# Full attentions leave their sum in place, the expert blocks add it, and TensorE multiplies constants at the seams

## The edit

In the full attentions the scaled input plus the projected output is written over `c.A` and no longer into a tile of its own, and it is not added to `c.X` there. The expert phases of layer 0 add it to `c.X`, one sequence in each of their first 16 steps, on VectorE. TensorE gets products of constants (an identity with 512 columns of the mask, bf16), whose results nobody reads: at the start, in the first bodies and at the end of attention phases, at the end of the routing, and at the start and the end of expert phases. They are 404 in all: 98 in each attention with `n > 0` and 26 at the end of each of the three attentions, 36 at the end of the routing, 10 at the start of each of four expert phases and 18 at the end of three.

```diff
+def idle_products(nc, c, ps, count):
+
+    for _ in range(count):
+        nc.tensor.matmul(ps, c.idb[:, :], c.mask[:, 0:512], start=True, stop=True)
...
-        self.add_steps = ph.chain("add_steps", 2 if self.kind.full else 1)
+        self.add_steps = ph.chain("add_steps", 1)
...
-        a1 = ph.sb("a1", [P, 2, D])
...
             def stream(g, k):

-                return a1[:, k, :] if run_of(g).kind.full else x_of(g)[:, k, :]
+                return c.A[:, 2 * (g % SEQS) + k, :] if run_of(g).kind.full else x_of(g)[:, k, :]
...
                     for k in range(2):
-                        ins = nc.vector.scalar_tensor_tensor(a1[:, k, :], c.A[:, 2 * s + k, :],
-                                                             run.f.keep[:, s % KEPT, k:k + 1], y[:, k, :], ALU.mult, ALU.add)
+                        n = c.A[:, 2 * s + k, :]
+                        ins = nc.vector.scalar_tensor_tensor(n, n, run.f.keep[:, s % KEPT, k:k + 1], y[:, k, :],
+                                                             ALU.mult, ALU.add)
                     add_steps.step(ins)
-                    dve.wait_ge(add_steps.sem, add_steps.so_far(s))
-                    add_steps.step(nc.vector.scalar_tensor_tensor(x, a1[:, :, :], 0.5, x, ALU.mult, ALU.add))
...
+            if n > 0:
+                idle_products(nc, c, pv_ps, 28)
             for i in bodies:
                 for u in range(8):
                     if alive(i - 2):
                         first(i - 2, u)
+                    if n > 0 and (i == 2 or i == 3 and u < 6):
+                        idle_products(nc, c, pv_ps, 2)
...
                     if u == 3 and alive(i):
                         project_qk(i)
                         project_v(i)
+                        if n > 0 and i < 2:
+                            idle_products(nc, c, pv_ps, 28 - 14 * i)
...
+            pe.wait_ge(pv_taken.sem, pv_taken.after(items - 1))
+            idle_products(nc, c, pv_ps, 26)
...
             # route_phase, end of the TensorE program
+            idle_products(nc, c, c.ps[:, 3, :], 36)
...
             # moe_phase, VectorE
+                if not layer and 0 <= i < SEQS:
+
+                    x, a = c.X[:, 2 * i:2 * i + 2, :], c.A[:, 2 * i:2 * i + 2, :]
+                    nc.vector.scalar_tensor_tensor(x, a, 0.5, x, ALU.mult, ALU.add)
...
             # moe_phase, TensorE, after its three first waits
             expert = {b: E for b in range(shared)}
+            idle_products(nc, c, up_ps[0][0], 10)
...
                     ins.then_inc(down_done.sem, 1)
+            if not shared:
+                idle_products(nc, c, up_ps[(blocks - 1) % 2][0], 18)
```

## What the kernel has to compute

```python
def _L0_ffn_ref(x, ...):            # called "full attention" and "layer 0 experts" below
    hn = _layernorm(x, ln1_g, ln1_b)
    ...                             # q, k, v, softmax over all keys, o
    x = x + (o @ wo + bo)           # this sum is the tile a (or A) below
    hn2 = _layernorm(x, ln2_g, ln2_b).reshape(-1, h)
    idx = jnp.argmax(hn2 @ gate_w + gate_b, axis=-1)
    ...                             # the chosen expert's two products: moe
    return x + moe.reshape(b, s, h)

x = L0_attn_x
x = x + 0.5 * _L0_ffn_ref(_layernorm(x, axis=-1), ...)
x = x + _L0_attn_ref(_layernorm(x, axis=-1), ...)       # causal
x = x + 0.5 * _L0_ffn_ref(_layernorm(x, axis=-1), ...)
x = x + 0.5 * _L1_ffn_ref(_layernorm(x, axis=-1), ...)
x = x + _L1_attn_ref(_layernorm(x, axis=-1), ...)       # band
x = x + 0.5 * _L1_ffn_ref(_layernorm(x, axis=-1), ...)
return x
```

## Baseline

| what | before |
|---|---|
| time, median of 3 runs | 2114.68 us |
| lowest and highest run | 2108.84 and 2123.15 us |
| the profiled execution: its time, its span | 2117.52 us, 2115.7 us |
| granted TensorE clock, mean over the span | 0.925 |
| TensorE busy (matmul) | 1755.4 us, 83% |
| VectorE busy | 1332.0 us, 63% |
| ScalarE busy | 1063.2 us, 50% |
| GpSimd busy | 814.2 us, 38% |

### Profiler output for the unedited kernel

How to read it: one execution, slowest core, us unless ns; L and a number is a source line. 1 busy time by engine, 2 the same in 40 slices (tenths; PEclk the granted TensorE clock), 3 DMA queues, 4 the chain that set the end, 5 groups by cost and what they waited for, 6 DMA issues and landing times. The chain is left out here.

```text
span 2115.7 us, 53114 instructions
## 1 busy us (share of the span) xinstructions
PE 1755.4 (83%) x19000; PEld 1326.6 (63%) x19000; DVE 1332.0 (63%) x4591; ACT 1063.2 (50%) x1898; POOL 814.2 (38%) x1124
## 2 busy tenths in 40 slices
PE   2788886957998888887697979995899995999994
PEld 1355445944555544454696869994355553999994
DVE  4799973227887788996327854443588886234444
ACT  1577763424666677776245634442355553234441
POOL 4355523432323345542345743333235544003331
PEclk8799997967999999999798989997799997999997
DMA  6454521234443443341224311113444531101114
GB/s 144 106 134 124 127 74 46 62 92 99 114 117 101 106 103 99 99 115 27 59 56 118 107 53 49 49 50 78 100 123 134 134 100 54 30 23 50 49 50 139
DMA packets 216026, 184.87 MB, mean 87 GB/s; under 512 B 25281, under 2 KB 190657, under 8 KB 215754
## 3 DMA queue, kind: packets, MB, share of 16 engines
q1 hardware_dynamic: 192776, 147.67, 27.7%
q0 software_dynamic: 13184, 27.42, 4.0%
q10 hardware_dynamic: 9810, 6.39, 1.1%
HBM read 98.91 MB, written 84.62 MB: 87 GB/s over the span
## 5 line engine op out<-in xcount | busy, mean ns | idle before, releaser
L996 ACT ACTIVATE prob<-ps 128x1024 f32<-128x1024 f32 (+2 forms) x512 | 454.6, 888 | 298.5 <-PE ps L1312 294.7
L1136 DVE TENSOR_REDUCE m<-ps 128x4 f32<-128x1024 f32 (+1 forms) x384 | 416.9, 1086 | 122.5 <-PE ps L1294 120.3
L1725 POOL DMA_INDIRECT outs<-y,x_in x220 | 210.8, 958 | 486.9 <-DVE y L1665 371.2
L1757 PE MATMUL ps<-xT,ws 128*128 128x128 f32 x2896 | 363.3, 277 | 0.5 <-ACT xT L1686 0.5
L1757 PEld LDWEIGHTS ps<-xT,ws 128*128 128x128 f32 x2896 | 351.4, 194 | 3.2 <-ACT xT L1686 0.8
L1644 DVE TENSOR_TENSOR hidT<-sg,ps 128x512 f32<-128x512 f32 x174 | 119.5, 687 | 282.1 <-ACT sg L1676 282.1
L1773 PE MATMUL ps<-w,hidT 128*128 (+1 forms) x2016 | 266.5, 275 | 1.2 <-DVE hidT L1644 1.2
L1294 PE MATMUL ps<-k,q 48*128 48x256 bf16 (+3 forms) x2048 | 193.7, 269 | 84.7 <-DVE m L1136 46.4
L1330 PE MATMUL ps<-prob,v 128*32 128x256 f32 (+4 forms) x4608 | 250.0, 337 | 0.3
L1773 PEld LDWEIGHTS ps<-w,hidT 128*128 128x128 f32 x2016 | 244.9, 192 | 1.7 <-issue 1.6
L1676 ACT ACTIVATE sg<-ps 128x512 f32<-128x512 f32 x174 | 103.9, 597 | 273.3 <-PE ps L1757 273.3
(11 more groups left out here) (300 smaller groups left out, 3054.7 us busy)
## 6 DMA issues: line engine op xcount, KB each, us to landing
parts<-part SPq DMA_DIRECT2D x128, 192.0 KB
q<-parts SPq DMA_DIRECT2D x128, 192.0 KB, 3.5
k<-parts SPq DMA_DIRECT2D x128, 192.0 KB, 4.5
parts<-part SPq DMA_DIRECT2D x128, 128.0 KB
x_in<-rows SPq DMA_DIRECT2D x220, 66.0 KB, 1.9
parts<-part SPq DMA_DIRECT2D x128, 64.0 KB
w<-in_w SPq DMA_DIRECT2D x16, 384.0 KB, 3.7
w<-in_w SPq DMA_DIRECT2D x16, 256.0 KB, 5.3
```

The costliest lines, as they stand in the source:

```text
L996: nc.scalar.activation(prob[:, unit % 4, :, 0:width], second_ps[:, :, 0:width], ACT.Exp, scale=SCALE).then_inc(exp_done.sem, 1)
L1136: ins = nc.vector.reduce_max(m[:, :, :, u], first_ps[:, :, 0:kind.first_width].rearrange("p h (t k) -> p t h k", t=2), AX)
L1725: nc.gpsimd.indirect_dma_start(out=c.outs[:, :], out_offset=bass.IndirectOffsetOnAxis(ap=x_in[:, i % TURN, D:D + 1].bitcast(I32), axis=0), ...
L1757: ins = nc.tensor.matmul(up[w][:, f * P:(f + 1) * P], weights[:, f * P:(f + 1) * P], xT[:, (i + 1) % 4, :], start=bool(layer), stop=bool(l ...
```

## A guess before measuring

VectorE was taken to pace the steady full attention and TensorE the expert phases, with a clock of 0.50 at the seams. Gains of 9 + 12 + 6 less 4 make 23 us, giving 2091 us, range 2072 to 2110.

## Measured

The edit saved 0.74% of the run time.

The changed kernel takes 2099.44 us (median of 8 runs, 2093.82 to 2100.57). The kernel before takes 2115.38 us (8 runs, the three of above among them, 2108.84 to 2123.15). The ratio is 0.9926, with a 95% interval of 0.9909 to 0.9944: faster by 0.74%, within the 1%.

The account below looks back on a forecast made before the run.

Parts of the forecast that it names:

- The addition: 32 full-attention items: taking 0.42 us off VectorE, with about 10% slack, gains 0.3 us each, 9 us; free in expert phases.
- The fills: Second and third attention fills: constant products keep the clock at 1.00, gaining 6 us each, 12 together.
- the long stretch at 0.50: Where the second attention fills: TensorE runs at 0.50 for most of 440 to 505 us, its products taking twice their time.
- a gain of 6: Starts of expert phases: some 4 us of dense work at 0.50 speeds up, 1.5 us each, 6 together.
- a cost of 4: Layer 0 seams and routing: 26 products outlast VectorE's last copy, TensorE leaves late, 1 to 2 us each, 4 in all.
- The rival: Blocks and fills: clock stays at 0.50, 404 products at 0.43 us overrun their waits, about 2145 us; slower by over 1%: 0.07.

## Looking back

### Why the prediction was right in direction and range, and too high in its gain

The prediction said 2091 us, with 2072 to 2110 as its range, and gave a gain of over 1% the best chance, 0.57. Measured were 2099.44 us against 2115.38 us, a gain of 0.74%: inside the range, but in the outcome that had 0.36.

**The main cause of the measured outcome.** The gain of 16 us has two sources of about equal size, and a third part of the change cancels itself. The addition taken out of the full attentions brings 8.5 us (alone: 2103.87 us against 2112.41, ratio 0.9968, interval 0.9952 to 0.9984). The constant products in the fills of the second and third attention (a fill is the start of the phase, up to its first exponential) bring 9.5 us more (both: 2094.42 us, ratio 0.9927). By the ratios, which fit the 16 us better, the two are 6.8 and 8.7 us. The products at the seams, that is at the ends and starts of phases, bring nothing on top of these (the whole change: ratio 0.9926), because TensorE then leaves phases last and the clock falls all the same where the experts start. With fewer of them at the ends the whole change gained 1.38% instead (2081.35 us against 2111.69).

**The addition: 9 us forecast, 8.5 measured.** The step was that VectorE sets the pace of a full attention, and that 0.3 us of the 0.42 would be gained in each of 32 items. The size held: 8.5 us over 32 is 0.27 us. An operation of 0.42 us with another result and no waits, put in the same place, took all of it back (2111.40 us against 2111.69, ratio 1.0002, interval 0.9990 to 1.0014). So it is VectorE's time, not the wait that fell away with it. The first attention has no constant products before its end, and it shows the effect alone: its last exponential comes at 324.0 us before, 319.0 with the addition moved, 323.3 with that operation in its place; over all eight traces it is 316.6 to 321.9 in the five without an operation there and 323.3 to 324.0 in the three with one.

The place held only in part, and there the right size has some luck in it. The steady part of that attention, where VectorE is busy 13.48 of 15 us and 10 of the 16 additions lie, was only 1.1 us shorter on average (190.6 against 191.7 us). Its last part, from the last transposes to the last exponential, was 3.8 us shorter (61.6 against 65.4), with 4 additions in it that take 1.7 us together, and there VectorE is busy 45.0 of 64.5 us, 70%. (In the other full attention the two parts are 2.9 and 2.4 us.) More was gained in the last part than was taken out, so a part comes by another way, and the clock is the likely one: in that part it is at 0.50 for 10.3 us before, 3.7 with the addition moved and 13.2 with the operation in its place. The kernel with the addition moved and products at the seams alone had 10.2 us at 0.50 there, and took 63.6 us, near the 64.5 of before. How much is VectorE's time itself and how much is the clock was not taken apart by a run. In the expert phases the addition was forecast to cost nothing, and no cost is seen: the first experts took 89.0 us with the addition alone and 87.8 before, but 87.9 in the kernel with the extra operation, which has the same additions there; these three have 7.1, 5.3 and 5.3 us at 0.50.

**The fills: 12 us forecast, 9.5 measured.** The step was 6 us for each of two fills from a clock held at 1.00. The third attention's fill kept it: 45.0 us before, 39.5 after. The second's did not: 41.7 and 41.5 us, with 19.1 us of it still at 0.50. Here are both fills and the causal half behind the first, windows of the kernel before and then of the changed kernel; of the kernel before the causal half stands once whole and once in two parts:

```profile
447.60:489.30 41.70, 18.50 (x93) 10.08 (x93) 18.95 (x115) 6.50 (x14) 12.95 (x15) 0.50 0.45 117
489.30:671.50 182.20, 164.33 (x2349) 95.95 (x2350) 142.14 (x884) 113.74 (x188) 52.22 (x60) 0.96 0.44 109
489.30:504.70 15.40, 13.37 (x127) 6.87 (x127) 8.77 (x57) 7.21 (x11) 4.35 (x5) 0.50 0.31 80
504.70:671.50 166.80, 150.96 (x2225) 89.08 (x2224) 133.38 (x828) 106.53 (x177) 47.88 (x55) 1.00 0.45 112
...
1458.40:1503.40 45.00, 24.97 (x115) 11.57 (x115) 19.61 (x45) 7.82 (x16) 13.30 (x15) 0.54 0.52 122
```

```profile
445.20:486.70 41.50, 32.20 (x156) 13.80 (x159) 19.31 (x118) 6.30 (x14) 12.95 (x15) 0.77 0.49 124
486.70:665.60 178.90, 160.82 (x2354) 94.53 (x2354) 141.84 (x880) 113.59 (x188) 52.23 (x60) 1.00 0.45 111
...
1450.50:1490.00 39.50, 32.18 (x177) 13.87 (x182) 18.38 (x45) 7.73 (x17) 12.96 (x15) 0.91 0.54 132
```

PEclk is the third number from the end of a row. TensorE does 13.7 us more work in the second fill (32.20 less 18.50), all of it constants, and the first exponential comes 0.2 us sooner. The gain comes behind it: the causal half, the first of this phase, took 182.2 us before and 178.9 after. Before, its first 15.4 us ran at 0.50, the end of the long stretch at 0.50 that the forecast had seen (it named 440 to 505 us), and all the rest at 1.00. With the products in the fills it took 178.4 to 179.4 us in four traces, without them 181.6 to 184.9 in four. So the stretch ended early, as forecast, and what was lost are the 3 us of the fill itself. They are lost only beside the long rows of products at the seams: without products at the seams, and with fewer at the ends, this fill took 38.4 us with 12.3 and 11.5 us at 0.50; with all 404 it took 41.5 and 42.2.

**The seams: a gain of 6 and a cost of 4 forecast, nothing measured.** This is the step that failed. Its gain was 1.5 us at each of four starts of experts, for 4 us of dense work at 0.50 that would run at 1.00. The last experts did gain 2.0 us (290.6 to 288.6) and the third 0.7, but the first and second lost 0.4 and 0.3. At the first, the clock was at 1.00 just behind the constants (345.5 to 347.5 us) and fell to 0.50 between 347.5 and 351.5 us, when the experts' own products came. Its cost was named rightly, TensorE leaves the block late, and was too small: the waits from the table to the first expert transposes grew by 1.7, 1.2, 0.6 and 0.1 us, and those from the last expert product to the first transposes of an attention by 1.0 and 2.0, 6.6 in all. With the addition and only these products the kernel took 2111.68 us, 7.8 more than with the addition alone. (Of the 10.4 us between those two traces, longer waits at the borders are 7.4, the expert phases give 3.3 back, and 6.3 lie in attentions and the routing.) With short ends, that is 12 fewer products at the ends of two attentions and of the routing, and 6 fewer at the ends of three expert phases, the whole change took 2081.35 us (ratio 0.9862, interval 0.9843 to 0.9881). The waits ahead of the first two experts were then 3.5 and 3.3 us instead of 5.1 and 5.1 (the last two did not get shorter), and the first three experts ran at 1.00 throughout, in 86.4, 86.4 and 200.7 us instead of 88.2, 88.0 and 202.9. Against the kernel before the four expert phases gain 7.6 us in that trace. So the mechanism behind the 6 us was right, and the rows of products at the ends, as long as they were, spoiled it. The ends were shortened all together, and what each of them is worth was not measured.

The Trainium skill, on its page "TensorE: Matmul & The Clock Gate" (the section "What's actually happening"), says that "the default state is throttled, and activity releases the throttle". The fills agree: 0.54 before and 0.91 with constants multiplied, in the third attention. Its section "HAM oscillation — how this bites in real kernels" puts the falls of the clock in one kernel down to long waits of TensorE. At the first experts no wait was long: the idle times ahead of the fall were 0.24, 0.91 and 0.86 us, and with the short ends, where they were 0.31, 0.73 and 0.87 us, the clock did not fall. So long waits do not explain this fall.

**The rival.** The strongest way to the other side was a clock that stays at 0.50 and 404 products that overrun their waits, about 2145 us. The first half did not come: the mean clock rose from 0.925 to 0.959. The second came in part, as the 6.6 us above.

**What stays open.** Why the clock falls behind 36 products ahead of the first experts and not behind 24: the traces show it at the first and the second experts, and no run took it apart. It need not be the number. A rival that was not tested is the place in time: the fewer products end earlier, and so does the stretch of a few us with little work behind them. At the third experts the short ends did not do away with the fall but moved it ahead of the experts' own products, which speaks for this rival. Nor do the runs add up well: the products alone changed nothing that can be measured (2109.48 us, ratio 0.9993), the addition alone 0.32%, both together 0.74%. The missing 0.35% is a little more than the uncertainties of the three ratios taken together, about 0.28%. And single traces scatter: the first attention, identical code in the two kernels up to its end, had its last exponential at 316.6 with the fills' products and at 321.9 with the seams', 5.3 us apart. So a stage's difference of a few us in one trace is not shown by it alone; those that the account rests on come back in several traces.

### What to carry to other kernels

Work taken out of the engine that paces a phase can come back in good part, here 0.27 of 0.42 us for each item, even when it only moves to a phase where the engine has time; but look in the trace where it comes back, since in the first attention most of it came behind the steady loop. Constant products can hold TensorE's clock through a fill, and what they bring shows behind the fill as well as in it. At the end of a phase let them end before the other engines' last instruction, and count them from the trace: 12 more at each of three ends and 6 more at each of three others went with a gain of 0.7% instead of 1.4%.

### What had not been expected of the hardware

- More activity did not give more clock. With 26 and 10 constant products ahead of the first experts, the granted clock fell to 0.50 in the dense work behind them (0.72, 0.50 and 0.93 in windows of 2 us). With 14 and 10 it stayed at 1.00, with idle times of the same size behind them.
- A busy TensorE can stay at 0.50 for a while. Before, it was busy 13.37 of the first 15.4 us of the causal half, 87%, all at 0.50, and only then came 1.00. With constant products in the fill ahead of it 1.00 came 1.6 to 2.0 us after the start of this half, in four traces (in the changed kernel at 488.3 us, after 486.7).
- Times scattered little with the short ends: 2080.60 to 2081.49 us in four runs, against 2104.55 to 2118.47 in 28 runs of the kernel before. A high clock alone does not do it: the kernel with all 404 products and the addition in its old place had mean clocks of 0.954 to 0.972 and took 2103.01 to 2115.29 us in 12 runs.
